# First half of a layer closed on GpSimd, softmax weights moved into an exponent, denominators from pair sums

## The diff under test

- The exponent's bias is now the source score shifted by a constant (`dcol`), so that the source weight is in the exponential. The values are then the plain entity rows, the denominator's weight block is one of ones, and the setup's weight and value products are gone.
- The target scores (`s_scores`) move from after step (0, 3), with GpSimd's product ahead of them, to VectorE alone, ahead of the first step.
- In steps 2 to 5 of superblocks 2 to 4 GpSimd adds blocks 0 and 2, and blocks 1 and 3, of the exponentials; the denominators of two such steps then take four matmuls in place of eight.
- GpSimd takes the elementwise operations of the first half's closing, with semaphores in place of drains; VectorE keeps the reductions and the small columns. `divide0` moves from ahead of superblock 7's binarising to behind block 1 of superblock 6's.

```diff
-FIRST_AT = (((5, 0), 0), ((6, 2), 1), ((6, 3), 2), ((6, 5), 3), ((6, 7), 4), ((7, 0), 5), ((7, 3), 6), ((7, 4), 7))
-NEGATIVE_AT = (6, 0)
-WEIGHTS_AT, SCORES_AT = (7, 1), (0, 3)
+FIRST_AT = (((5, 0), 0), ((5, 7), 1), ((6, 4), 2), ((6, 7), 3), ((7, 0), 4), ((7, 1), 5), ((7, 4), 6))
+PAIRED_S, PAIRED_T = (2, 3, 4), (2, 3, 4, 5)
+NEGATIVE_AT = (5, 5)
+WEIGHTS_AT = (7, 2)
...
 # GpSimd
-            nc.gpsimd.tensor_tensor(tmp[:, :, 0:F], h[0][:, :, 0:F],
-                                    wrow[:, 0, 0, :].unsqueeze(1).to_broadcast([P, NB, F]),
-                                    ALU.mult).then_inc(Z["s_made"], 1)
+            def add_pairs(s, t):
+                n = NT * s + t
+                pool.wait_ge(Z["t_used"], NT * s)
+                pool.wait_ge(Z["e_full"], SB * (n + 1))
+                nc.gpsimd.tensor_tensor(PS[t % 4], exps[:, n % 4, 0:2, :], exps[:, n % 4, 2:4, :],
+                                        ALU.add).then_inc(Z["paired"], 1)
             def divide0():
                 pool.wait_ge(Z["inverted"], 1)
-                nc.gpsimd.tensor_tensor(A, A, fst[:, 0, B].unsqueeze(2).to_broadcast([P, HB, F]), ALU.mult)
-                pool.drain()
-                nc.gpsimd.tensor_tensor(A, A, h[res(0)][:, B, 0:F], ALU.add)
-                pool.drain()
-                nc.gpsimd.tensor_scalar(tmp[:, B, 0:F], A, 0.0, -BIG, ALU.min, ALU.max)
-                pool.drain().then_inc(C["recips"], 1)
+                nc.gpsimd.tensor_tensor(A0, A0, wide(fst[:, 0, B0]), ALU.mult).then_inc(Z["closing"], 1)
+                pool.wait_ge(Z["closing"], 1)
+                nc.gpsimd.tensor_tensor(A0, A0, H0, ALU.add).then_inc(Z["closing"], 1)
+                pool.wait_ge(Z["closing"], 2)
+                nc.gpsimd.tensor_scalar(T0, A0, 0.0, -BIG, ALU.min, ALU.max).then_inc(C["recips"], 1)
+                pool.wait_ge(C["recips"], 1)
+                nc.gpsimd.tensor_scalar(A0, A0, 0.0, BIG, ALU.max, ALU.min).then_inc(Z["closing"], 1)
+                pool.wait_ge(Z["closing"], 3)
+                nc.gpsimd.tensor_tensor(A0, A0, H0, ALU.add).then_inc(Z["closing"], 1)
+            # add_up0: one add, after ScalarE's exponential; center0: an add and a square;
+            # norm0: three products; values0: a copy and a product
             for s in range(1, NS):
-                if s == NS - 1:
-                    divide0()
                 binarise0(s, 0)
                 for k in range(1, SB):
                     binarise0(s, k)
+                    if s == NS - 2 and k == 1:
+                        divide0()
                     if s + 1 < NS:
                         next_load(s, k - 1)
                 if s + 1 < NS:
                     next_load(s, SB - 1)
+                if s == NS - 2:
+                    add_up0()
+                for t in range(NT):
+                    if paired(s - 1, t):
+                        add_pairs(s - 1, t)
+            center0()
+            norm0()
+            values0()
...
 # TensorE, sums0
-                for k in range(SB):
-                    mm = nc.tensor.matmul(den[32 * k:32 * k + 32, :], VD[:, SB * t + k, :], exps[:, n % 4, k, :], ...)
+                if not paired(s, t):
+                    for k in range(SB):
+                        mm = nc.tensor.matmul(den[32 * k:32 * k + 32, :], VD[:, :], exps[:, n % 4, k, :], ...)
+            def sums_of_pairs(s, t):
+                pe.wait_ge(Z["paired"], pairs_to(s, t + 1) + 1)
+                for k in range(SB):
+                    nc.tensor.matmul(den[32 * k:32 * k + 32, :], VD[:, :], PS[t % 4 + k // 2][:, k % 2, :], ...)
...
                         if NT * s + t in turns:
                             turn0(*turns[NT * s + t])
+                        if paired(s, t - 2) and t % 2:
+                            sums_of_pairs(s, t - 3)
                         sums0(s, t)
...
 # ScalarE
-                                             bias=ycol[:, b:b + 1]).then_inc(Z["e_full"], 1)
+                                             bias=dcol[:, b:b + 1]).then_inc(Z["e_full"], 1)
...
 # VectorE, first()
-                values0()
                 binarise0(3)
                 more_weights(1)
                 bound_rows()
+                s_scores()
                 guard_rows(0)
...
-                        if (s, t) == SCORES_AT:
-                            s_scores()
```

More of the change, by code:

```diff
@@ L33 @@
 W_TOP = 60.0
-LOW = 120.0
+LOW = 165.0
 MASK = 1.0
@@ L181, in build @@
         numT = numF[0:F1, 0:CW]
-        ent_t = ring[:, 4096:6144].rearrange("p (b f) -> p b f", f=F)
         x_t = ring[:, 6144:8192].rearrange("p (b f) -> p b f", f=F)
@@ L187, in build @@
         VW = [nat[:, 1, k].bitcast(F32).rearrange("p (b f) -> p b f", f=F) for k in range(2)]
+        ent_t = VW[0]
         MT = sb("MT", [F, 2 * F], F32)
@@ L192, in build @@
         TP = ring[:, :].rearrange("p (t i) -> p t i", t=TR)
-        VD = nat[:, 1, 2, 0:2048].bitcast(F32).rearrange("p (b f) -> p b f", f=32)
+        VD = nat[:, 1, 2, 0:64].bitcast(F32)
         IND = nat[:, 1, 2, 2048:2048 + NB * KS].rearrange("p (b k) -> p b k", k=KS)
+        PS = [nat[:, 1, 3, 2048 * m:2048 * m + 2048].bitcast(F32).rearrange("p (k i) -> p k i", k=2)
+              for m in range(2)] + [diag[:, 2 * m:2 * m + 2].rearrange("p c k j -> p c (k j)") for m in range(2)]
         N16 = [nat[:, 0, k].rearrange("p (q j) -> p q j", j=NB) for k in range(SB)]
@@ L248, in build @@
         Z = {n: sem("z_" + n) for n in (
-            "ext_ready", "ext_mm", "ext_max", "inverted", "s_made", "squares", "squares_all", "zeroed", "w_ready", "lev_ready", "cols_ready",
-            "values_ready", "ind_ready", "x_kept", "s_turned", "s_out", "s_rows", "warep_ok", "xt_mm", "xt_ok", "row_mm", "row_ok", "binned", "turned", "evacuated", "counted",
+            "ext_ready", "ext_mm", "ext_max", "inverted", "closing", "averaged", "deviated", "squares", "squares_all", "zeroed", "lev_ready", "cols_ready",
+            "paired", "ind_ready", "x_kept", "s_turned", "s_out", "s_rows", "warep_ok", "xt_mm", "xt_ok", "row_mm", "row_ok", "binned", "turned", "evacuated", "counted",
             "bins", "folded", "levels", "x_ok", "e_full", "t_used", "num_ok", "nat_mm", "agg_ok",
@@ L297, in sums_of, with paired, pairs_to @@
             return rowp if s == NS - 1 else Wp[2 * (s % 2):2 * (s % 2) + 2]
+        def paired(s, t):
+            return s in PAIRED_S and t in PAIRED_T
+        def pairs_to(s, t):
+            return sum(paired(m // NT, m % NT) for m in range(NT * s + t))
         def branch(eng, fast, general):
@@ L426, in adj_load @@
                 pool.dma_start(nat[:, 0, k, :], adj_v[s * SB + k]).then_inc(Z[f"adj{k}"], 16)
-            nc.gpsimd.memset(VD[:, :, :], 0.0).then_inc(Z["zeroed"], 1)
+            nc.gpsimd.memset(VD[:, 1:32], 0.0)
+            nc.gpsimd.memset(VD[:, 0:1], 1.0)
+            pool.drain().then_inc(Z["zeroed"], 1)
             pool.wait_ge(loaded0, 32)
@@ L482, in _ @@
                 next_load(0, k)
-            pool.wait_ge(Z["x_kept"], 1)
-            pool.wait_ge(Z["x_ok"], 1)
-            nc.gpsimd.tensor_tensor(tmp[:, :, 0:F], h[0][:, :, 0:F],
-                                    wrow[:, 0, 0, :].unsqueeze(1).to_broadcast([P, NB, F]),
-                                    ALU.mult).then_inc(Z["s_made"], 1)
+            def add_pairs(s, t):
[4 more added lines that the diff above has]
+                                        ALU.add).then_inc(Z["paired"], 1)
@@ L490, in divide0, with wide, score_row @@
+            B0 = slice(0, HB)
+            A0, T0, H0 = agg[:, B0, 0:F], tmp[:, B0, 0:F], h[0][:, B0, 0:F]
+            def wide(col):
+                return col.unsqueeze(2).to_broadcast([P, HB, F])
+            def score_row(t):
+                return wrow[:, 1, t, :].unsqueeze(1).to_broadcast([P, HB, F])
             def divide0():
-                B = slice(0, HB)
-                A = agg[:, B, 0:F]
                 pool.wait_ge(Z["inverted"], 1)
-                nc.gpsimd.tensor_tensor(A, A, fst[:, 0, B].unsqueeze(2).to_broadcast([P, HB, F]), ALU.mult)
@@ new lines, in divide0, with add_up0 @@
+                pool.wait_ge(Z["closing"], 2)
[4 more added lines that the diff above has]
+                nc.gpsimd.tensor_tensor(A0, A0, H0, ALU.add).then_inc(Z["closing"], 1)
+            def add_up0():
+                pool.wait_ge(C["activated"], 1)
+                pool.wait_ge(Z["closing"], 4)
+                nc.gpsimd.tensor_tensor(A0, A0, T0, ALU.add).then_inc(Z["closing"], 1)
@@ new lines, in center0, with norm0 @@
+            def center0():
+                pool.wait_ge(Z["averaged"], 1)
+                nc.gpsimd.tensor_tensor(A0, A0, wide(fst[:, 3, B0]), ALU.add).then_inc(Z["closing"], 1)
+                pool.wait_ge(Z["closing"], 6)
+                nc.gpsimd.tensor_tensor(T0, A0, A0, ALU.mult).then_inc(Z["closing"], 1)
+            def norm0():
+                pool.wait_ge(Z["deviated"], 1)
```

(88 more changed lines are left out.)

## The program it belongs to

```python
def layer0(x, ent, adj, W, a):          # x, ent: 4096 x 64; adj: 4096 x 4096 of 0 and 1
    scores = (x @ W @ a[:64])[:, None] + (ent @ W @ a[64:])[None, :]
    e = where(scores > 0, scores, 0.2 * scores)
    e = where(adj > 0, e, -9e15)
    return elu(softmax(e, axis=1) @ ent + x)
x = layernorm(x + layer0(x, ent, adj, W, a))
# layers 1 to 3: the same adjacency, x on both sides, each ending in layernorm(x + ...)
```

## Baseline

| | |
|---|---|
| time, median of 3 | 758.54 us (757.28 to 759.46) |
| the profiled execution | 760.86 us, span 759.2 us |
| TensorE busy | 654.1 us (86%) |
| VectorE busy | 612.8 us (81%) |
| GpSimd busy | 515.2 us (68%) |
| ScalarE busy | 391.8 us (52%) |

### Profiler output for the unedited kernel

The page is one execution under the profiler, slowest core; times in us unless marked ns, Lnnn a source line. Parts: engine busy times, 40 slices in busy tenths (PEclk is TensorE's granted clock), DMA queues, the critical chain, the costliest instruction groups (busy, mean ns, idle before and its releaser), DMA issues.

```text
span 759.2 us, 9524 instructions
## 1 busy us (share of the span) xinstructions
PE 654.1 (86%) x3485; PEld 237.0 (31%) x3485; DVE 612.8 (81%) x660; ACT 391.8 (52%) x953; POOL 515.2 (68%) x189
## 2 busy tenths in 40 slices
PE   2768898999999888996899989889998897999991
PEld 1523243332333332322233322322332242233330
DVE  6867475585757689968999998899999879999976
ACT  2476697998979776752521544153144514414400
POOL 2228646444625530069699998989999997999930
PEclk9988899999999998998899999999999999999995
DMA  8996979958779502072254245234434433543311
GB/s 212 193 236 130 260 202 258 241 115 235 136 197 173 161 17 95 2 277 74 98 216 161 73 155 173 106 111 171 169 113 159 166 111 112 178 155 111 112 28 31
DMA packets 27014, 112.46 MB, mean 148 GB/s; under 512 B 7376, under 2 KB 7376, under 8 KB 15568
## 3 DMA queue, kind: packets, MB, share of 16 engines
q1 hardware_dynamic: 21840, 78.21, 28.8%
q0 software_dynamic: 4608, 33.56, 22.6%
q10 hardware_dynamic: 512, 0.02, 0.0%
HBM read 127.44 MB, written 17.89 MB: 191 GB/s over the span
## 4 chain that ended last, share of the span: by engine, by line
DVE 35%; PE 19%; issue 8%; DVEq 7%; ACT 4%; POOLq 1%; POOL 1%; ACTq 0%
DVE nat L1652 22%; PE accp L594 12%; DVE ring L1934 4%; PE Wall L839 3%; PE Wall L842 1%; ACT ring L1154 1%; DVE tmp L1475 1%; DVEq L1477 1%; ACT stg L1166 1%; ACT nat L994 1%; DVE agg L1438 1%; DVEq L1554 1%; PE Rall L619 1%; DVE Rall L1462 1%; DVE fst L1485 1%
## 5 line engine op out<-in xcount | busy, mean ns | idle before, releaser
L1652 DVE SCALAR_TENSOR_TENSOR nat<-Wall,qcol,stg 128x2048 f32<-128x2048 f32 (+1 forms) x145 | 306.7, 2169 | 9.8 <-issue 5.6
L594 PE MATMUL accp<-nat 128*64 128x512 f32 x1064 | 252.0, 610 | 32.6 <-DVE nat L1652 30.8
L536 POOL TENSOR_TENSOR ring<-ring,stg 128x2048 f32<-128x2048 f32 x59 | 269.2, 4570 | 0.0
L1934 DVE SCALAR_TENSOR_TENSOR ring<-accp,ccol,stg 128x512 f32<-128x512 f32 x256 | 172.7, 744 | 59.4 <-PE Wall L842 57.1
L1154 ACT ACTIVATE ring<-ring,ycol 128x512 f32<-128x512 f32 x256 | 166.0, 725 | 38.3 <-DVE ring L1934 37.8
L528 POOL TENSOR_SCALAR ring<-drow,qcol 128x2048 f32<-128x2048 f32 x59 | 116.7, 1981 | 72.6 <-DMA drow<-rowD 57.0
L594 PEld LDWEIGHTS accp<-nat 128*64 128x64 f32 x1064 | 74.2, 138 | 190.4 <-issue 128.1
L839 PE MATMUL Wall<-ring,nat 128*64 128x512 f32 x448 | 121.5, 668 | 8.2 <-ACT ring L1154 8.2
L594 PE MATMUL accp<-ring,nat 128*64 128x512 f32 x472 | 114.3, 606 | 0.0
L439 POOL TENSOR_SCALAR nat<-nat 128x4096 uint8<-128x4096 bf16 x28 | 100.7, 3608 | 0.8 <-issue 0.2
L426 POOL DMA_DIRECT2D nat<-in_adj_dram x32 | 20.2, 634 | 99.5 <-PE Rall L791 93.9
(11 more groups left out here) (207 smaller groups left out, 455.2 us busy)
## 6 DMA issues: line engine op xcount, KB each, us to landing
stg<-maskT SPq DMA_DIRECT2D x48, 1024.0 KB, 4.8
nat<-in_adj_dram POOLq DMA_DIRECT2D x32, 1024.0 KB, 11.1
maskT<-stg SPq DMA_DIRECT2D x8, 2048.0 KB, 15.2
drow<-rowD SPq DMA_DIRECT2D x6, 1024.0 KB, 4.7
drow<-rowD SPq DMA_DIRECT2D x1, 1536.0 KB, 11.8
ring<-n_L_gnn_entity_embs_dram SPq DMA_DIRECT2D x1, 1024.0 KB, 5.3
ring<-in_x_dram SPq DMA_DIRECT2D x1, 1024.0 KB, 11.4
out_dram<-h SPq DMA_DIRECT2D x2, 512.0 KB, 3.8
```

The lines of the kernel that those rows point to most:

```text
L536: nc.gpsimd.tensor_tensor(TP[:, q % TR, :], TP[:, q % TR, :], mtile[n % MR][:, :, b % SB], ALU.mult).then_inc(C["ptiles"], 1)
L594: mm = nc.tensor.matmul(accp[c // 2][a:a + F, :], values[:, b, :], t[:, CW * c:CW * c + CW], start=(b == 0), stop=(b == NB - 1))
L1652: e = v.scalar_tensor_tensor(out=T[:, d % TR, i], in0=Wall[:, i], scalar=qcol[:, par, b:b + 1], in1=mtile[n % MR][:, i, b % SB], op0=ALU.m ...
L1934: v.scalar_tensor_tensor(out=exps[:, n % 4, k, :], in0=accp[0][:, :], scalar=ccol[:, b:b + 1], in1=M8[s % 2][:, t, :, k], op0=ALU.max, op1 ...
```

## Expected

Layer 0 was taken as bound by GpSimd's product at the start, TensorE from 75 to 245 us and VectorE from 271 to 331 us. Sum: 758.5 - 6 - 5 - 6 + 3 = 744.5 us, range 736 to 753.

## On the chip

Faster: a run takes 0.75% less time than it did.

The changed kernel takes 752.58 us (median of 6, 750.89 to 754.57) beside 758.71 us for the kernel before: a ratio of 0.9925, 95% interval 0.9901 to 0.995. It is faster, by 6.1 us and not by the 14 us of the forecast, and 752.58 lies near the upper end of the range.

A forecast was written before the change was run, and what follows sets the result against it.

The forecast's parts named there:

- The start: Layer 0's start: TensorE's 4.51 us wait and slow matmuls go, scores fit VectorE's idle time; 6 us gained.
- The pair sums: From 75 to 245 us, TensorE the limit: pair sums halve denominators in 12 steps, 6.5 us, counted as 5.
- The end: From 271 to 331 us, VectorE the limit: some 12 us go to GpSimd, TensorE then limits; 6 us gained.
- The stall against it: Division, about 9 us, ahead of superblock 6's blocks 2 and 3, needed at (5, 0), (5, 1): 3 us lost, net.
- The rival that the prediction named: GpSimd's serial chain stalls TensorE at (5, 0), (5, 6) and paired superblocks: 763 us; slower by over 0.3% given 0.06.

## Looking back

### Why the prediction was wrong

The main cause of the small gain: the division that moved to GpSimd stands ahead of a block that TensorE needs 8 us sooner than GpSimd can have it. TensorE waited 8.02 us at the opening of superblock 5. With the division put two blocks later and nothing else changed, the kernel took 745.4 us in place of 752.6, and superblock 5 took 37.4 us in place of 47.2; with ScalarE's exponential put one step earlier as well, 741.5 us and 33.6 us, where the kernel before the change had 33.0. As ratios to the kernel before, run beside each, the three times are 0.9925, 0.9839 and 0.9796. So some 10 to 11 us of the change's gain were lost in superblock 5.

Term by term, by the starts of the superblocks in the two traces:

- *The start, 6 us expected.* Right in kind and nearly in size: 7.3 us up to the end of superblock 0. TensorE's wait of 4.51 us for the first binarised block is gone, and so are the slow matmuls behind it (3.68 us for eight, now 1.94). The scores do fit into VectorE's wait ahead of the first step: they end at 42.8 us, and the step opens at 43.0. No run takes this part back alone; the traces carry it.
- *The pair sums, 5 us expected.* Right in kind, and about right in size. Superblocks 2 to 4 are 7.3 us shorter, and with the pair sums taken out the kernel took 760.0 us, 7.4 more. But one fall of TensorE's clock fewer behind ScalarE's bins (in one of three superblocks in place of two) is some 1.5 us of the 7.3, as an estimate. Superblocks without such a fall took 33.0 us before and 31.1 to 31.6 after, which makes 5 to 6 us for the three. The forecast took 5 of a counted 6.5 us, and the one trace of each kernel can't tell these apart.
- *The end, 6 us expected.* Superblock 6 and the way from superblock 7 to layer 1 gave 7.9 us together. VectorE's elementwise work left its queue, as forecast (its busy time fell by 12.2 us in all), and TensorE's idle time in superblock 6 fell from 8.4 to 3.1 us. The drain of 12.42 us on GpSimd went too, and with it a wait of 2.59 us of TensorE for the last binarising, at (5, 6), which the forecast had set against the stall and which stands in these 7.9 us. In superblock 7 TensorE was never idle before, where the forecast had VectorE as the limit up to 331 us, so that its 1.8 us aren't VectorE's: eight numerator matmuls at its start took 1.94 us in place of 3.63. The size is thus in part luck with the clock. No run takes this part back alone.
- *The stall against it, "3 us net".* This is the step that failed: the division stands ahead of blocks 2 and 3 of superblock 6, which TensorE needs at (5, 0) and (5, 1), and 3 us were put for it. Superblock 5 grew by 14.2 us, and 9.9 of them went when the division alone was moved: 8.0 of waiting and most of the rest slow matmuls right behind it. The 3 us were set and not worked out. The prediction had the division at about 9 us; it took 11.7 us, because its fourth operation took 3.67 us. With the load's issue and 3.6 us of binarising behind it, block 2 came 15.9 us after the reciprocal that starts the chain. VectorE is at most four steps ahead of TensorE, and here the division began 8.0 us before TensorE asked for the block (213.4 and 221.4 us). 15.9 less 8.0 is the wait. With the forecast's own 9 us and this lead, the same sum gives about 5 us of wait.
- *What the prediction left out.* The exponential also moved, to just ahead of ScalarE's bins, which TensorE waits for in each superblock. The wait grew from about 1 to 2.1 us, and slow matmuls followed it. With the division moved, superblock 5 took 37.4 us, and with the exponential one step earlier as well, 33.6 us. The 1.2 us of waiting are the exponential's; the rest of the 3.8 us is the clock, and it stays open whether the shorter wait decides that: with the exponential one step earlier and the division left in its place, the matmuls behind 0.96 us of waiting were slow (3.62 us), and the kernel took 753.1 us, no less than the changed one.
- *Layers 1 to 3* were 1.7 us longer in the one trace of the changed kernel (429.6 against 427.9 us). The same code took 426.5 to 428.1 us in the other runs' traces, so this is taken as scatter and not as a cost of the change.

With the terms as they measured, 758.5 - 7.3 - 7.3 - 7.9 + 14.2 = 750.2 us; with layers 1 to 3 as traced 751.9, and 752.6 was timed.

The rival that the prediction named, a serial chain on GpSimd with TensorE waiting at the opening of superblock 5, was real at that one place, and superblock 5's growth took more than half of the gain and not all of it. The stalls that it had at (5, 6) and in the paired superblocks did not come: TensorE's waits for binarised blocks add up to 8.0 us in the whole trace. It isn't GpSimd's load that does it: with no pair sums in superblock 4 GpSimd was idle for 14.4 us ahead of the division, and superblock 5 still took 47.5 us. It is the place of one chain in an engine's queue.

The slow matmuls are TensorE's clock. The granted clock was 1.00 from 200 to 225 us and 0.80 from 225 to 250 us, a mix of the full 2.4 and of 1.2 GHz, and what came before was the 8.02 us of idleness; the step right behind the second wait, 2.13 us long, took 3.68 and 1.85 us, at a granted clock of 0.50 from 248 to 252 us. The fall is not the same after each wait: in this same trace 0.96 us of waiting for the bins was followed by 3.36 us in superblock 2 and by 1.94 in superblocks 3 and 4. What decides it stays open.

### What to carry to other kernels

When work moves to an engine that feeds another in order, write down for each item behind it when it is wanted and when it now comes: start of the chain, plus its length, plus the item itself, less the lead of the consumer. Here 11.7 us of closing could wait two blocks and superblock 5 was 9.9 us shorter for it; in front of these blocks it took more than the start of the kernel had gained. Moving it wasn't quite free: superblock 6 became 1.7 to 1.9 us longer. An operation put into a queue "between" others also delays what follows it there, on ScalarE as on GpSimd, so check the queue's next item and not only the operation's own inputs.

### What the runs showed of the hardware

- One operation of the same shape on GpSimd took 1.04 or 3.67 us: a minimum and then a maximum into another tile (L522), and a maximum and then a minimum in place (L524), both on 128x1024 f32, and the same in the kernel with the division moved. Whether the order or the place makes it wasn't tried. The Trainium skill, "GPSIMD Engine Reference", section "Engine selection", has operations of two inputs about twice as slow as on VectorE and those of one input at roughly the line rate. The additions agree (2.40 us on GpSimd, 1.23 on VectorE for the same size), and so does the 1.04 us, beside 1.22 us of a VectorE reduction of as many elements; the 3.67 us doesn't, and the measurement decides.
- A tiny operation of VectorE, 16 elements a row, took 1.38 us in place of 0.17. The timelines of VectorE and GpSimd after the change:

```profile
257.48 1.22 DVE L1479 TENSOR_REDUCE fst<-agg 128x16 f32<-128x1024 f32 x1
258.78 1.38 DVE L1481 TENSOR_SCALAR fst<-fst 128x16 f32<-128x16 f32 x1
...
277.56 0.17 DVE L1489 TENSOR_SCALAR fst<-fst 128x16 f32<-128x16 f32 x1
```

```profile
249.40 14.29 POOL L453 TENSOR_SCALAR nat<-nat 128x4096 uint8<-128x4096 bf16 x4
```

It ended at 260.16 us, where GpSimd's third binarising block of four ended (249.40 us plus three quarters of 14.29 is 260.1). The reduction just before it, beside the same binarising, took its usual 1.22 us. The Trainium skill, "SBUF — State Buffer", section "Who interferes with whom", says that VectorE's `tensor_scalar` can enter a mode that takes the port pair it shares with GpSimd, that whoever issues first holds the pair for a whole instruction while the other blocks, and that a reduction never contends on trn2. The trace agrees in both.

The same holds in the other five traces with this code: the operation took 1.30, 1.30, 1.66, 2.29 and 3.12 us, and each time it ended within 0.1 us of the end of a binarising block (a block taken as a quarter of the four's time). TensorE pays for it. VectorE's next maximum, ScalarE's exponentials and its evacuation behind them are late by as much, and TensorE's wait for that evacuation was the operation's time less 0.21 or 0.22 us in all six traces. With the division behind block 3 and the exponential earlier, VectorE's and TensorE's timelines show the longest of them:

```profile
244.82 3.12 DVE L1481 TENSOR_SCALAR fst<-fst 128x16 f32<-128x16 f32 x1
```

```profile
252.66 1.94 PE L855 MATMUL Rall<-identf,nat 128*128 128x128 f32 x8 [2.90 <-ACT stg L1242]
```

The changed kernel has 1.17 us there. The difference of 1.7 us is what superblock 6 lost in that run (37.58 us for 35.90).

- A drain on GpSimd took 12.42 us in the kernel before, 2.5 us after an adjacency load had been issued from GpSimd, and the next drain, one operation later, 0.17 us. With semaphores in its place the same operation started 0.07 us after the one before it ended (213.40 and 1.91, then 215.38). It started after 0.08 us also where a load had been issued 6.1 us ahead, with the division behind block 3. That the drain waits for the loads is only argued.
